# Second node phase of a four-layer graph kernel: inverse roots by GpSimd's power operation instead of ScalarE's square root

## The diff under test

In the second node phase, GpSimd adds EPS to the variances of a chunk (125x5) and raises the sums to the power -0.5 from a column of constants; ScalarE's square root and VectorE's reciprocal go for this phase. GpSimd does chunk c + 1 ahead of the split of chunk c. ScalarE loads the table of Exp once, ahead of the phase. VectorE gets a wait on ScalarE's copy of the normalised rows of the chunk before. The first, third and fourth phase keep the square root.

```diff
--- before.py
+++ after.py
@@ -53,7 +53,7 @@
 READ = {2: (4, 5, 3, 6, 7), 3: (1, 2, 3, 4, 5)}
 POOLS = (4,)
 ACTS = (0, 1, 2, 3)
-STEPS = {1: (17, 1), 2: (25, 3), 3: (21, 3), 4: (26, 0)}
+STEPS = {1: (17, 1), 2: (24, 3), 3: (21, 3), 4: (26, 0)}
 AHEAD = 2
 PB = 2
 PK = 0
@@ -297,6 +297,7 @@
         s_var = sems("variances", range(1, 5))
         s_root = sems("roots", range(1, 5))
         s_scores = sem("scores_ready")
+        s_shifted = sem("variances_shifted")
         s_exp = sem("scores_exped")
         s_zeroed = sem("counts_zeroed")
         s_copied = sems("sums_copied", (1, 2))
@@ -549,9 +550,15 @@
             pool.wait_ge(s_tabout[1], TURN * NC)
             gathers(1)
 
-            steps = 3
-            pool.sem_inc(s_split)
-            with pool.Fori(0, NC) as c:
+            def inverse_roots(c):
+
+                hold(pool, "pool", s_var[2], c + 1)
+                pool.tensor_scalar(small[:, 5, 0:CH], mean_var[:, :, 1], EPS, None, ALU.add).then_inc(s_shifted, 1)
+                hold(pool, "pool", s_shifted, c + 2)
+                pool.tensor_tensor(small[:, 2, 0:CH], small[:, 5, 0:CH], small[:, 3, 0:CH], ALU.pow).then_inc(s_root[2], 1)
+
+            def split_rows(c):
+
                 done = [0]
 
                 def step(ins):
@@ -568,6 +575,15 @@
                 step(pool.tensor_tensor(part[2], left[:, :, :], high(left, wd), ALU.subtract))
                 assert done[0] == steps
                 pool.sem_inc(s_split)
+            steps = 3
+            pool.sem_inc(s_split)
+            pool.wait_ge(s_passed, 2)
+            pool.memset(small[:, 3, 0:CH], -0.5).then_inc(s_shifted, 1)
+            inverse_roots(0)
+            with pool.Fori(0, NC - 1) as c:
+                inverse_roots(c + 1)
+                split_rows(c)
+            split_rows(NC - 1)
             for l in (2, 3):
                 pool.wait_ge(s_tabout[l], TURN * NC)
                 if l == 2:
@@ -787,8 +803,9 @@
                     act.wait_ge(s_var[n], c * 2 + 1)
                     act.activation(small[:, 5, 0:CH], small[:, 4, 0:CH], ACT.Sqrt).then_inc(s_root[n], 1)
 
-                act.wait_ge(s_var[n], c * roots + roots)
-                act.activation(small[:, 5, 0:CH], mean_var[:, :, 1], ACT.Sqrt, bias=eps[:, 0:1]).then_inc(s_root[n], 1)
+                if n != 2:
+                    act.wait_ge(s_var[n], c * roots + roots)
+                    act.activation(small[:, 5, 0:CH], mean_var[:, :, 1], ACT.Sqrt, bias=eps[:, 0:1]).then_inc(s_root[n], 1)
                 if last is not None:
                     exponentials(last)
                 for j in between[0:2]:
@@ -821,6 +838,8 @@
                     act.sem_inc(s_prod[n])
                 if n < 3:
 
+                    if n == 2:
+                        warm(ACT.Exp)
                     act.wait_ge(s_passed, n)
                     if n == 1:
                         warm(ACT.Sqrt)
@@ -1331,7 +1350,10 @@
                 if middle is not None:
                     middle()
                 dve.wait_ge(s_root[n], c * roots + roots)
-                step(dve.reciprocal(col(2), col(5)))
+                if n == 2:
+                    dve.wait_ge(s_kept, c + (NC + 1))
+                else:
+                    step(dve.reciprocal(col(2), col(5)))
                 for j in range(CH):
                     step(dve.tensor_scalar((xn if n < 4 else xc)[:, j, :], ta[:, j, :], mean_var[:, j, 0:1], col(2)[:, j:j + 1],
                                            ALU.subtract, ALU.mult), j == CH - 1)
```

## The program it belongs to

```python
def _layernorm(x, axis=-1, eps=1e-05):
    m = jnp.mean(x, axis=axis, keepdims=True)
    v = jnp.var(x, axis=axis, keepdims=True)
    return (x - m) / jnp.sqrt(v + eps)
...
    x = _layernorm(x + _L0_gnn_ref(...), axis=-1)   # a weight per relation, summed over edges, relu
    x = _layernorm(x + _L1_gnn_ref(...), axis=-1)   # leaky messages, mean over edges, concat, W2
    x = _layernorm(x + _L2_gnn_ref(...), axis=-1)   # attention: exp(s_src + s_dst), normalised over edges
    x = _layernorm(x + _L3_gnn_ref(...), axis=-1)   # sum over edges, dense, relu, unit length
```

## Where the time went without the edit

| | |
|---|---|
| time, median of 3 runs | 2179.33 us (2176.66 to 2182.89) |
| the profiled execution, own time | 2172.88 us |
| its span in the trace | 2171.1 us |
| PE busy | 1830.9 us, 84% |
| DVE busy | 1558.6 us, 72% |
| ACT busy | 1092.9 us, 50% |
| POOL busy | 1364.4 us, 63% |
| granted TensorE clock, mean | 0.954 |

### Its profile

One profiled execution on the slowest core, in us unless ns is written; L12 is line 12 of the kernel. 1 busy time (PEld: TensorE's weight loads), 2 busy tenths in 40 slices (PEclk: granted clock), 3 DMA queues, 4 the chain that ended last, 5 costly groups with the idle time before them and its releaser, 6 DMA issues.

```text
span 2171.1 us, 54559 instructions
## 1 busy us (share of the span) xinstructions
PE 1830.9 (84%) x14465; PEld 1470.4 (68%) x14466; DVE 1558.6 (72%) x4362; ACT 1092.9 (50%) x2591; POOL 1364.4 (63%) x1394
## 2 busy tenths in 40 slices
PE   2888888888888888885799999999999997599697
PEld 1655555555555555554688888888888886577486
DVE  7666666766666666664599999999999996445356
ACT  5677777777777777772222222222222223555352
POOL 4777777777777777772677777777777772311011
PEclk9999999999999999996799999999999997599899
DMA  7333333333333333331233333323332320000000
GB/s 216 84 92 90 90 87 91 92 91 91 87 90 89 92 92 91 87 86 30 44 68 64 68 67 65 68 65 68 63 68 63 69 63 20 25 7 12 12 12 18
DMA packets 210782, 150.70 MB, mean 69 GB/s; under 512 B 129625, under 2 KB 182078, under 8 KB 210621
## 3 DMA queue, kind: packets, MB, share of 16 engines
q0 software_dynamic: 54096, 96.42, 17.3%
q1 hardware_dynamic: 156108, 52.29, 10.0%
q10 hardware_dynamic: 544, 1.61, 0.2%
HBM read 141.95 MB, written 8.25 MB: 69 GB/s over the span
## 4 chain that ended last, share of the span: by engine, by line
issue 26%; DVE 25%; POOL 22%; PE 15%; DVEq 5%; ACT 4%; DMA 3%; ACTq 0%; POOLq 0%; SPq 0%; PEldq 0%; PEld 0%
POOL early L506 21%; DVE late L1553 10%; PE banks L1069 8%; DVE shared L1542 4%; DVE turns L1553 3%; DMA early<-table_x,idx 2%; DVEq L350 2%; PE banks L1122 1%; DVE turns L1528 1%; DVE early L1575 1%; PE banks L1017 1%; DVEq L1575 1%; DVE shared L1336 1%; DVEq L1587 1%; ACT turns L627 1%
## 5 line engine op out<-in xcount | busy, mean ns | idle before, releaser
L506 POOL DMA_INDIRECT early<-table_x,idx x735 | 717.2, 976 | 247.4 <-issue 225.3
L506 POOL DMA_INDIRECT turns<-table_msg,idx x588 | 571.5, 972 | 184.2 <-issue 180.3
L1017 PE MATMUL banks<-acc,late 125*128 125x240 bf16 x3528 | 388.1, 267 | 27.9 <-DVE turns L1560 27.9
L1017 PEld LDWEIGHTS banks<-acc,late 125*128 125x128 bf16 x3528 | 339.7, 99 | 49.9 <-issue 33.2
L901 PE MATMUL banks<-turns,early 128*128 128x200 bf16 x2352 | 236.7, 250 | 103.7 <-DMA early<-table_x,idx 103.5
L1427 DVE TENSOR_TENSOR counts<-counts,banks 125x625 f32 x196 | 157.9, 806 | 223.0 <-PE banks L901 211.9
L1553 DVE TENSOR_SCALAR late<-srow,nodes 125x512 bf16<-125x512 f16 x882 | 276.1, 381 | 50.2 <-issue 32.3
L901 PEld LDWEIGHTS banks<-turns,early 128*128 128x128 bf16 x2352 | 194.3, 98 | 167.7 <-DMA early<-table_x,idx 163.9
L1407 DVE TENSOR_SCALAR late<-iota,turns 128x626 bf16<-128x626 f16 x784 | 261.2, 396 | 64.4 <-issue 62.0
L586 ACT ACTIVATE idx<-indices 128x4 int32 (+1 forms) x392 | 77.3, 197 | 449.1 <-DVEq L1599 446.1
L627 ACT ACTIVATE turns<-iota,turns 128x200 bf16<-128x200 f16 x784 | 295.1, 451 | 0.1
(11 more groups left out here) (173 smaller groups left out, 2841.8 us busy)
## 6 DMA issues: line engine op xcount, KB each, us to landing
turns<-in_ea_t SPq DMA_DIRECT2D x196, 64.0 KB
early<-table_x,idx POOLq DMA_INDIRECT x735
shared<-in_src SPq DMA_DIRECT2D x49, 224.0 KB
turns<-in_src SPq DMA_DIRECT2D x49, 224.0 KB
turns<-table_msg,idx POOLq DMA_INDIRECT x588, 2.4
table_x<-late SPq DMA_DIRECT2D x5, 420.0 KB
x<-in_x_windows SPq DMA_DIRECT2D x5, 320.0 KB, 7.2
acc<-in_x_t SPq DMA_DIRECT2D x1, 1562.5 KB
```

Source lines behind the costliest of these rows:

```text
L506: pool.indirect_dma_start(rows[:, b, k, 0:TABW[l]] if l > 0 else xrows[:, b, k, :, :].rearrange("p m f -> p (m f)"), None, tables[l].ap(), ...
L1017: last = pe.matmul(picked[t], hot_of(w)[:, t, :], ypieces[:, w, :], start=(w == 0), stop=(w == NW - 1))
```

## A guess before measuring

The prediction took an engine-to-engine chain per chunk as the bound, the new root waiting for GpSimd's split. Three turns at 0.5 us and 0.4 us at the first root eat up 1 to 2 us saved: about +0.5 us, 2180 us (2174 to 2186).

## Timing with the edit

New time over old: 1.0029, so close to no change.

| | before | after |
|---|---|---|
| time, median of 12 runs each on the same chips | 2182.36 us (2176.66 to 2183.54) | 2188.04 us (2183.34 to 2193.19) |
| ratio | | 1.0029, 95% interval 1.0018 to 1.0040 |
| span of the profiled execution | 2171.1 us | 2186.1 us |
| second node phase, in the trace | 80.39 us | 86.72 us |
| VectorE's wait for the five roots | 11.4 us | 20.0 us |

A forecast was written before the change was run, and what follows sets the result against it.

The forecast's parts named there:

- Within 0.3%: Whole kernel: the time stays within 0.3% of before, forecast 2180 us; chance 84%.
- The bound: Second node phase: one engine-to-engine chain per chunk; table loads ran beside GpSimd's split, whose end the new root must await.
- The size of the new root: GpSimd's root behind the split: add, handover and power 0.9 us; handover 0.27 us, each operation 0.2 to 0.4 us.
- The turn: Full turn of the second node phase: root 0.7 us later, 0.2 us back from the reciprocal, so 0.5 us more.
- The last turn: Last chunk's turn of the second node phase: counted among three turns at 0.5 us more each.
- The first chunks: First turns, no split ahead of the root: second chunk saves most of a 4.4 us wait; TensorE passes 1 to 2 us.
- the first root: First chunk's root in the second node phase: 0.4 us lost.
- The tail: End of the second node phase: VectorE's 5.3 us wait for the split stays.
- The counter-case: Power on GpSimd takes some 3 us, not 0.4 us, five times in the chain: about 2192 us; slower by over 0.3%, 12%.

## Looking back

### Why the prediction was wrong

The prediction forecast no change, 2180 us within 2174 to 2186; measured were 2188.04 us against 2182.36 us before, 0.29% slower (0.18% to 0.40%). Of the 8 us between 2180 and 2188, 3.0 us are the base: the forecast started from 2179.33 us, the median of three runs. With that base the measured ratio would have given 2185.7 us, still inside the range. "Within 0.3%", its likeliest case, came about by a hair, and the sum behind it, +0.5 us, was wrong: the second node phase grew by 6.3 us.

The main cause is the duration of GpSimd's power operation, in a root that stands behind GpSimd's split: 1.20 us on 125x5 elements. With a multiplication in its place, 0.20 us, the second node phase took 80.64 us against 80.39 us before, and the kernel's time was that of before (ratio 0.9992, interval 0.9981 to 1.0004); with the power it took 86.72 us. Of these 6.1 us, 4.0 us are four powers in the chain, 1.00 us each over the multiplication; that of the second chunk was over before TensorE was free for its rows. The other 2.0 us are TensorE's scores and sums ahead of those rows: 4.40 us at a granted clock of 0.50 in the changed kernel, 2.40 us at 0.95 in the multiplying one. No trace shows why the clock differed; of six kernels traced, one time each, the three with the power had TensorE wait 4.28 us for the first rows and stay at 0.50, and the three without it 2.97 to 3.26 us and rise to 0.75 to 0.95.

- **The bound: right.** It said that a turn of the phase is one chain through all engines, and that the old table loads ran beside GpSimd's split, so that a root put behind this split could not profit from their removal. Taking the loads out of the kernel before, with the root left on ScalarE's side, shortened the phase by 5.3 us; putting them back into the changed kernel lengthened it by only 0.7 us.
- **The size of the new root: the step that failed.** It put add, handover and power together at 0.9 us, with add and power at 0.2 to 0.4 us each, as if the power were one more tiny elementwise operation; no row of the kernel before has a power in it. From the split's end to the root's end are 2.3 us: 0.66 us until the add starts, 0.24 us for it, 0.18 us between, 1.20 us for the power. The sum is 1.4 us off, and the power alone 0.8 to 1.0 us of it. The two handovers, 0.66 and 0.18 us against 0.27 us in all, are the rest: at the first, the chain of waits shows the sequencer at the split's last signal and at the loop's own line there, steps that a gap inside the loop's body does not have.
- **The turn: wrong in size.** It forecast 0.5 us more per middle turn; measured were 15.15 us against 13.21 us, 1.94 us more, since VectorE normalised 2.41 us behind the split's end and not 0.47 us as before. With the multiplication the turn was 14.13 us, 0.9 us more than before.
- **The last turn: wrongly taken for a middle one.** It had been 11.17 us and not 13.21 us, because ScalarE had no sums to copy and one table load less there; the changed kernel needed 15.14 us for it, a loss of 4.0 us in one turn. Behind it 1.2 us came back, 1.0 us of it since the normalising no longer ran beside the split (1.37 us instead of 2.40 us). Net this step was 0.8 us off.
- **The first chunks: right, but for the first root.** It said that the second chunk would save most of a wait of 4.4 us, and that TensorE's order would let 1 to 2 us of it through. The turn to that chunk was 3.6 us shorter, TensorE's order took 2.0 us of it back in the next, and 1.6 us were left. At the first root, 1.3 us were lost instead of 0.4 us, the same power. These terms add up to the phase: 1.3 - 1.6 + 3 x 1.94 + 0.8 = 6.3 us, where 1.3 is the first root and 0.8 the last turn; the prediction had 0.4 us for the first root, -1 to -2 us, and 3 x 0.5 us.
- **The tail: right.** VectorE waits 5.4 us for the split there, 5.3 us before.
- **The counter-case: the right mechanism, oversized.** It named a slow power, at 3 us and five times in the chain, with 2192 us and a chance of 12% for slower by over 0.3%. The power took 1.2 us and was in the chain four times; together with the 3.0 us of the base that left the range.

The slow operation and its place were both needed. With the power kept, but each root issued one chunk earlier, ahead of the split, the phase was 79.96 us and the time the same as before (ratio 0.9991, 0.9979 to 1.0003). It did not fall further, because VectorE's normalising then ran beside GpSimd's split and took 3.79 us instead of 1.37 us, and because VectorE still waited 1.04 us for each root.

The Trainium skill, page "ScalarE: Activation LUTs", section "What ACT_TABLE_LOAD costs", puts a load at about 1283 ns and adds a drain of some 1380 ns for each switch of set. The trace agrees with the first, 1.28 us in every row shown; the second is not seen here. These are ScalarE's neighbours of the load that starts at 1857.36 us in the kernel before, by its timeline:

```profile
1856.64 0.70 ACT L586 ACTIVATE turns<-banks 125x640 f32<-125x640 f32 x1
...
1858.65 0.72 ACT L758 ACTIVATE shared<-early 81x625 f32 x1
```

The copy ahead ends at 1857.34 us, the load takes 1.28 us, and the copy behind starts at 1858.65 us. The measurement decides: a load was 1.3 us in this chain.

### To carry to other kernels

When a small operation is moved to another engine, look first at what stands ahead of it in that engine's program, since the move is worth only what remains after the other work's end. Here, with the same root on the same engine, the phase was 6.3 us longer than before where the root stood behind the split, and 0.4 us shorter where it stood ahead. Do not price an operation by a cheap one of the same shape; measure it, since inside a chain its duration is paid in every turn in which nothing else ends later. And look whether the load that is taken away bounds the turn also in the new arrangement: here its removal was worth 5.3 us with the root left where it was and 0.7 us with the root moved.

### What the runs showed of the hardware

- GpSimd's power operation took 1193 to 1209 ns on 125x5 float32, a multiplication of the same operands 195 to 197 ns.
- TensorE's twenty matmuls of scores and sums took 4.40 us at a granted clock of 0.50 and 2.40 us at 0.95.
- VectorE's `tensor_scalar` of 125x128 float32, 341 ns in the median, took up to 1381 ns beside GpSimd's `tensor_tensor` of 125x660, and five of them 3.79 us instead of 1.37 us; GpSimd's 1.29 us did not grow there. The Trainium skill, page "SBUF — State Buffer", section "Who interferes with whom", tells of a port pair that the two engines share and that one instruction holds as a whole, and names `tensor_scalar` among those that can take it. By that rule the loser waits for the other's instruction to end. The trace fits it without proving it: the longest single one, 1381 ns, lies under 341 + 1286 = 1627 ns, the most that waiting out one whole instruction of GpSimd would give. A `tensor_tensor` of VectorE with one operand in PSUM kept its 0.81 us beside the split (at 1857.34 us in the kernel before).
